# Row maxima turned in 32x32 blocks on VectorE and placed by DMA, with a new start, in a two-layer cross-attention kernel

**Profiler page.** The page is one execution under the profiler, slowest core; times in us unless marked ns, Lnnn a source line. Parts: engine busy times, 40 slices in busy tenths (PEclk is TensorE's granted clock), DMA queues, the critical chain, the costliest instruction groups (busy, mean ns, idle before and its releaser), DMA issues.

```text
span 330.4 us, 6638 instructions
## 1 busy us (share of the span) xinstructions
PE 307.3 (93%) x2404; PEld 177.3 (54%) x2404; DVE 243.6 (74%) x498; ACT 224.7 (68%) x489; POOL 67.9 (21%) x227
## 2 busy tenths in 40 slices
PE   4778889899989999999999999999999999999996
PEld 1534445454544545555556555555464766657674
DVE  6349769669989897898988898889961657557634
ACT  3434676746868785877976596757878677678681
POOL 9224212532322121234212323212220000000000
PEclk9999999999999999999999999999999999999999
DMA  4269422343200000023000121000000000000000
GB/s 144 58 230 285 104 49 58 91 119 73 67 15 2 9 3 0 2 50 95 3 2 2 42 63 41 9 2 16 3 3 0 2 0 2 0 0 2 17 0 33
DMA packets 16880, 14.00 MB, mean 42 GB/s; under 512 B 1872, under 2 KB 15952, under 8 KB 16720
## 3 DMA queue, kind: packets, MB, share of 16 engines
q1 hardware_dynamic: 16848, 13.58, 15.0%
HBM read 4.92 MB, written 0.52 MB: 16 GB/s over the span
## 4 chain that ended last, share of the span: by engine, by line
PE 70%; DVE 11%; ACT 6%; DMA 4%; SPq 3%; issue 3%; POOL 1%; DVEq 0%; POOLq 0%; ACTq 0%
PE ps L1053 12%; PE ps L1013 7%; DVE neg_max L816 6%; PE ps L1036 5%; PE ps L1223 4%; PE ps L1231 4%; PE ps L1209 4%; PE ps L1173 3%; PE ps L1240 3%; PE ps L1193 3%; PE ps L940 3%; PE ps L1032 2%; PE ps L935 2%; PE ps L1117 2%; PE ps L1110 2%
## 5 line engine op out<-in xcount | busy, mean ns | idle before, releaser
L816 DVE TENSOR_REDUCE neg_max<-ps 128x1 f32<-128x512 f32 (+1 forms) x192 | 125.6, 684 | 20.8 <-PE ps L1036 10.5
L647 ACT ACTIVATE probs_t<-ps 128x512 f32<-128x512 f32 x192 | 106.8, 600 | 36.8 <-PE ps L1013 36.1
L1036 PE MATMUL ps<-k_stack_cross,q_stack_cross 64*128 64x512 bf16 x128 | 40.6, 383 | 2.6 <-DMA k_stack_cross<-part_pc 1.6
L570 POOL TENSOR_TENSOR neg_part<-neg_max,zeros 128x4 bf16<-128x4 f32 (+1 forms) x48 | 10.8, 225 | 152.8 <-DVE neg_max L816 152.8
L1013 PE MATMUL ps<-q_stack_cross,k_stack_cross 64*128 64x256 bf16 x256 | 38.2, 273 | 0.8 <-ACT probs_t L647 0.5
L1053 PE MATMUL ps<-probs_t,v_ones_cross 128*32 128x256 f32 x512 | 34.3, 385 | 0.5
L1013 PEld LDWEIGHTS ps<-q_stack_cross,k_stack_cross 64*128 64x128 bf16 x256 | 14.1, 94 | 16.6 <-issue 4.2
L1032 PE MATMUL ps<-k_stack_self,q_stack_self 64*128 64x256 bf16 x128 | 20.6, 273 | 1.0 <-DMA q_stack_self<-part_ps 0.5
L1053 PEld LDWEIGHTS ps<-probs_t,v_ones_cross 128*32 128x32 f32 x512 | 14.0, 109 | 12.8 <-issue 6.8
L1036 PEld LDWEIGHTS ps<-k_stack_cross,q_stack_cross 64*128 64x128 bf16 x128 | 11.1, 93 | 17.2 <-DVE neg_max L816 8.4
L1013 PE MATMUL ps<-q_stack_self,k_stack_self 64*128 64x256 bf16 x128 | 19.1, 273 | 0.9 <-ACT probs_t L647 0.6
(11 more groups left out here) (198 smaller groups left out, 587.4 us busy)
## 6 DMA issues: line engine op xcount, KB each, us to landing
k_stack_cross<-part_pc SPq DMA_DIRECT2D x24, 128.0 KB, 2.5
weights<-w_all SPq DMA_DIRECT2D x1, 1920.0 KB, 9.4
q_stack_self<-part_ps SPq DMA_DIRECT2D x24, 64.0 KB, 2.1
k_stack_self<-part_ps SPq DMA_DIRECT2D x24, 64.0 KB, 2.1
q_stack_cross<-part_qs SPq DMA_DIRECT2D x24, 64.0 KB, 2.0
c_in<-ctx_t SPq DMA_DIRECT2D x4, 256.0 KB, 3.8
weights<-w_all SPq DMA_DIRECT2D x1, 704.0 KB, 4.2
x_in<-x_t SPq DMA_DIRECT2D x4, 128.0 KB, 2.4
```

Of the source, the lines that this page charges most:

```text
L647: nc.scalar.activation(probs_t[:, n // UNIT % 3, n % UNIT, :, :], ps[:, 2 + n % 2, :].rearrange("p (t q) -> p t q", t=2), ACT.Exp, scale=D ...
L816: nc.vector.tensor_reduce(out, src, AX, ALU.max, negate=True).then_inc(ring_done, 1)
L1036: last = mm(ps[:, i % 2, :], q_stack[u][half(h), b % 2, h // 2, p * P:(p + 1) * P], k_stack[u][half(h), b % 2, h // 2, :], start=True, sto ...
```

**Timings so far.**

| | before |
|---|---|
| time, median of 3 | 331.94 us (331.86 to 334.44) |
| profiled execution | 332.13 us, span 330.4 us |
| TensorE products, busy | 307.3 us (93%) |
| VectorE busy | 243.6 us (74%) |
| ScalarE busy | 224.7 us (68%) |
| GpSimd busy | 67.9 us (21%) |
| chain that ended last | PE 70%, DVE 11%, ACT 6%, DMA 4%, SPq 3%, issue 3% |

**Reference program.**

```python
# layer 0, for each batch; H = 16 heads of 8; LQ = 256 queries, 256 (self) or 512 (cross) keys
q = _ln(q, g_sa, b_sa)
q = q + _mha(q, q, q, sa_wq, sa_wk, sa_wv, sa_wo)
q = _ln(q, g_qca, b_qca); k = _ln(k, g_kca, b_kca); v = _ln(v, g_vca, b_vca)
q = q + _mha(q, k, v, ca_wq, ca_wk, ca_wv, ca_wo)
h = _ln(q, g_out, b_out)
x = q + relu(h @ ffn_w1.T + ffn_b1) @ ffn_w2.T + ffn_b2
# inside _mha:
scores = einsum('bhqd,bhkd->bhqk', qh, kh) / sqrt(dh)
attn = softmax(scores, axis=-1)
o = einsum('bhqk,bhkd->bhqd', attn, vh)
# layer 1, on x and the context: self attention, SwiGLU, cross attention, SwiGLU
```

**Modification.** The warm-up products, the split first loads and the keys' first stack transfers from ScalarE's queue are new at the start. For the maxima, GpSimd writes its parts into columns 0 to 5 of 32-column blocks, once a group (not once a unit); VectorE turns the blocks of 32x32; two DMAs put the rows into the query stack; the transposes on TensorE, their ring slots and the merge are gone. The order strings of all engines are new, with scores issued in single steps.

```diff
-NEG_ROWS = slice(NEG_AT, NEG_AT + 2 * STEP + 1, STEP)
+NEG_PARTS = 6
+NEG_ROWS = slice(NEG_AT, P, 3 * STEP)
+BLOCK = 32
-AT_ONCE = [END_UNIT[s] - 1 for s in SEGMENTS[:2] + SEGMENTS[-1:]]
-RING = [x for t in range(TILES) for x in [("max", t)] ... ("turn_max", n) ...]
+GROUP_END = {n: i for i, n in enumerate(n for n, (u, b, g, p) in enumerate(UNITS) if p == T_KEYS[u] // TQ - 1)}
-STREAM = [x for ring in RING for x in [ring] + ...]
-EXPS = [("exp", n) for n in range(TILES)]
+STREAM = [x for t in range(TILES) for x in [("score", t, i) for i in range(products(t))] + [("max", t)]
+          + ([(kind, t // UNIT) for kind in ("neg", "turn_max", "place")] if t % UNIT == UNIT - 1 and t // UNIT in GROUP_END else [])]
+EXPS = [x for n in range(TILES) for x in (("score_t", n, 0), ("score_t", n, 1), ("exp", n))]
+WARM = 23
 ORDER = {
...
 # SP
-            load("x", 0)
-            sp.dma_start(C[:, :], c_all).then_inc(const_loaded, 16)
+            sp.dma_start(C[:, 0:C_MEAN], c_all[:, 0:C_MEAN]).then_inc(centre_loaded, 16)
+            sp.dma_start(C[:, C_MEAN:C_WIDTH], c_all[:, C_MEAN:C_WIDTH]).then_inc(const_loaded, 16)
+            def place(n):
+                u, b, g, _ = UNITS[n]
+                i = GROUP_END[n]
+                sp.wait_ge(neg_flipped, 2 * (i + 1))
+                if i >= 4:
+                    sp.wait_ge(scores_t, UNIT * GROUP_FIRST[i - 4] + 1)
+                for r in range(2):
+                    rows = q_stack[u][NEG_ROWS, b % 2, 2 * g:2 * g + 2, :].rearrange("p s (x r q) -> p s x r q", r=2, q=BLOCK)
+                    sp.dma_start(rows[:, :, :, r, :],
+                                 neg_turned[BLOCK * r:BLOCK * r + NEG_PARTS, i % 2, :, :, :, :].rearrange("p s a x q -> p s (a x) q"))\
+                        .then_inc(neg_placed[i % 4], 16)
 # ACT
+            act.dma_start(x_in[:, :], x_t[:, 0:TQ]).then_inc(x_first_loaded, 16)
+            def first_keys(j):
...
+                for m in range(PRODUCTS):
+                    if K_PART[m] == j:
+                        act.dma_start(k_stack["self"][m:P:STEP, 0, :, :], part["ps"][:, j, TQ:2 * TQ])\
+                            .then_inc(first_keys_stacked, 16)
 # DVE
-            def place(n):
...
-                nc.vector.scalar_tensor_tensor(rows, rows, keep[:, :],
-                                               turned_neg[:, 0:2 * width].rearrange("p (s q) -> p s q", s=2),
-                                               ALU.mult, ALU.add).then_inc(ring_done, 1)
+            def flip(n):
+                i = GROUP_END[n]
+                dve.wait_ge(neg_parted, 4 * (i + 1))
+                if i >= 2:
+                    dve.wait_ge(neg_placed[(i - 2) % 4], 32 * ((i - 2) // 4 + 1))
+                for x in range(2):
+                    nc.vector.transpose(neg_turned[:, i % 2, :, :, x, :].rearrange("p s a q -> p (s a) q"),
+                                        neg_part[HALF * x:HALF * x + HALF, i % 2, :, :, :].rearrange("p s a c -> p (s a) c"))\
+                        .then_inc(neg_flipped, 1)
 # PE
+            def warm(i):
+                if i == 0:
+                    pe.wait_ge(ones_set, 1)
+                for _ in range(2):
+                    mm(ps[:, 4, 0:TQ], ones16[:, 0:P], ones16[:, :], start=True, stop=True)
-            def turn_max(n):
...
-                        last = nc.tensor.transpose(out[:, at:at + P], neg_part[:, n % 2, qt, s, :], ident16[:, :])
-            def exp_scores(n):
...
-                if n % UNIT == 0:
-                    i = n // UNIT + (1 if u == "cross" and p == 0 else 0)
-                    pe.wait_ge(ring_done, RING_AT["turn_max", i] + 1)
+            def score_t(n, kt):
...
+                if n % UNIT == 0 and p == 0 and kt == 0:
+                    i = GROUP_OF[n // UNIT]
+                    pe.wait_ge(neg_placed[i % 4], 32 * (i // 4 + 1))
```

More of the change, by code:

```diff
@@ L85 @@
 END_UNIT = {s: FIRST_UNIT[s] + GROUPS * T_KEYS[s[0]] // TQ for s in SEGMENTS}
-AT_ONCE = [END_UNIT[s] - 1 for s in SEGMENTS[:2] + SEGMENTS[-1:]]
[L91 to L94, removed]
+GROUP_END = {n: i for i, n in enumerate(n for n, (u, b, g, p) in enumerate(UNITS) if p == T_KEYS[u] // TQ - 1)}
+GROUP_OF = [i for i, n in enumerate(GROUP_END) for _ in range(T_KEYS[UNITS[n][0]] // TQ)]
+GROUP_FIRST = [GROUP_OF.index(i) for i in range(len(GROUP_END))]
 CHAINS = {
@@ L129, in attended_steps, with stack_steps @@
     return [("back", u, b), ("wo", u, b)]
+def stack_steps(kind, b):
+    return ([("stack", kind, b, j, side) for j in range(3) for side in "qk"
+             if not (side == "q" and kind == "pc" or side == "k" and (kind == "qs" or (kind, b) == ("ps", 0)))]
+            + ([("rest", 0)] if (kind, b) == ("ps", 0) else [("rest", 1)] if (kind, b) == ("ps", 2) else []))
 def phase_steps(kind, b):
@@ L134, in phase_steps @@
         return (norm_steps("in", b) + [("load", "x", b + 1), ("affine", "in", b), ("proj", kind, b), ("split", kind, b),
-                ("stack", kind, b), ("v", "self", b)])
+                *stack_steps(kind, b)] + [("first_keys", j) for j in range(3) if b == 0] + [("v", "self", b)])
     if kind == "pc":
-        return (([("weights", 0)] if b == 0 else []) + [("proj", kind, b), ("split", kind, b), ("stack", kind, b), ("v", "cross", b)])
+        return (([("weights", 0)] if b == 0 else []) + [("proj", kind, b), ("split", kind, b), *stack_steps(kind, b), ("v", "cross", b)])
     if kind == "cn":
@@ L143, in phase_steps, with products @@
         return (attended_steps("self", b) + norm_steps("mid", b)
-                + [("affine", "mid", b), ("proj", kind, b), ("split", kind, b), ("stack", kind, b)])
+                + [("affine", "mid", b), ("proj", kind, b), ("split", kind, b), *stack_steps(kind, b)])
     return (attended_steps("cross", b) + norm_steps("out", b)
             + [("affine", "out", b), ("up", 0, b), ("up", 1, b), ("down", b)])
-STREAM = [x for ring in RING for x in [ring] + ([("neg", ring[1] // UNIT)] if ring[0] == "max" and ring[1] % UNIT == UNIT - 1 else [])]
-EXPS = [("exp", n) for n in range(TILES)]
+def products(t):
+    return QT if UNITS[t // UNIT][0] == "self" else 1
+STREAM = [x for t in range(TILES) for x in [("score", t, i) for i in range(products(t))] + [("max", t)]
+          + ([(kind, t // UNIT) for kind in ("neg", "turn_max", "place")] if t % UNIT == UNIT - 1 and t // UNIT in GROUP_END else [])]
+EXPS = [x for n in range(TILES) for x in (("score_t", n, 0), ("score_t", n, 1), ("exp", n))]
 WEIGHTED = [x for n, (u, b, g, p) in enumerate(UNITS)
@@ L185 @@
 LANE = ("", "", "_2", "_3")
+WARM = 23
 THREADS = {"A": STREAM, "E": EXPS, "W": WEIGHTED,
            **{c: [step for phase in chain for step in phase_steps(*phase)] for c, chain in CHAINS.items()},
-           "L": LAYER1, "Y": LAYER1_2, "Z": LAYER1_3}
+           "K": [("warm", i) for i in range(WARM)], "L": LAYER1, "Y": LAYER1_2, "Z": LAYER1_3}
 ORDER = {
     "SP": (
-        "CDCGGDDDCGGDDCGCCCCLLYZG"
+        "CCCCGDGGGDADADDDADCDAGGADGDAGCCCDAADDDADDADGDDADCAACDACAGAAAADCCCCCAAACAAAACCCACCCAAALAALYZ"
@@ L329, in vec @@
             return C[:, at:at + 1]
+        centre_loaded = signal("centre_loaded")
+        x_first_loaded = signal("x_first_loaded")
         const_loaded = signal("const_loaded")
@@ L374, in two_layers @@
         neg_parted = signal("neg_parted")
+        neg_flipped = signal("neg_flipped")
+        neg_placed = [signal(f"neg_placed_{i}") for i in range(4)]
         scores_t = signal("scores_t")
@@ L492, in _, with stack @@
             weights(W_FIRST, W_SECOND, w_second_loaded)
-            def stack(kind, b):
+            def stack(kind, b, j, side):
                 n, c = SPLIT_NO[kind, b], CHAIN_OF[kind, b]
                 src, slot = part[kind], b % 2
-                q_at, k_at = (0, TQ) if kind == "ps" else (0, 0)
                 u = "self" if kind == "ps" else "cross"
[L499 to L523, removed]
@@ new lines, in stack @@
+                if (kind, b, j, side) == stack_steps(kind, b)[0][1:]:
+                    if b == 0:
+                        sp.wait_ge(stacks_set[u], 2)
+                    if b:
+                        sp.wait_ge(stacked[kind], 16 * stacked_by(kind, b - 1))
+                    if b >= 2:
+                        sp.wait_ge(scores_t, UNIT * END_UNIT[u, b - 2])
+                    if b >= 2 and kind != "pc":
+                        sp.wait_ge(neg_set, 3)
+                        sp.dma_start(q_stack[u][NEG_AT:P:STEP, slot, :, :], clear[:, :]).then_inc(stacked[kind], 16)
@@ new lines, in stack @@
+                if j == 0:
+                    sp.wait_ge(first_made[c], n + 1)
+                else:
+                    sp.wait_ge(part_made[c], 2 * n + j)
+                for m in range(PRODUCTS):
+                    if side == "q" and Q_PART[m] == j:
+                        sp.dma_start(q_stack[u][m:P:STEP, slot, :, :], src[:, j, 0:TQ]).then_inc(stacked[kind], 16)
+                    if side == "k" and K_PART[m] == j:
```

(110 more changed lines are left out.)

93 lines of the change are left out of this document (43 added, 50 removed).

**Forecast.** The prediction took TensorE to bound the kernel wherever the change acts; 332 - 15 (transposes) - 4 (start) + 3 (placing path) was given as about 314, and 316 us with 2 us for gaps, between 308 and 326 us.

**After the run.** The edit saved 0.58% of the run time.

| | before | after |
|---|---|---|
| time, median of 20 | 332.17 us (331.49 to 335.80) | 330.67 us (328.96 to 334.72) |
| ratio | | 0.9942, 95% interval 0.9921 to 0.9963 |
| profiled execution | 332.13 us, span 330.4 us | 334.72 us, span 332.9 us |
| TensorE products, busy | 307.3 us, 2404 | 307.6 us, 2322 |
| VectorE busy | 243.6 us | 238.0 us |

The kernel is 0.6% faster, 1.9 us, where 316 us was forecast.

What follows compares the result with a forecast made beforehand.

Steps and rivals of the forecast that it cites:

- the 2 us for gaps: Across the engines' reordered streams: gaps that the new orders will hardly avoid, counted as a cost of 2 us.
- TensorE as the limit, 15 us for the transposes: TensorE, 150 to 200 us, almost never idle: taking 128 transposes of the maxima off it saves 15 us.
- Given back on the placing path, 3 us: Block transposes and two transfers before each group's transposed scores: mostly hidden, 3 us exposed at segment starts and last group.
- The start, 4 us: Kernel start: warm-up products speed the first products, stack transfers over two queues land some 3 us earlier; 4 us saved.
- VectorE, no new limit: VectorE loses 27.1 us of merges, gets 64 block transposes of at most 26 us, so doesn't become the limit.
- The other side: Placing transfer behind a stack's issues: TensorE waits 0.7 us in each of 32 groups, giving 335 us; slower by over 1%: 0.07.

**Why the prediction was wrong.**

The outcome is 0.9942 of the time before, 1.9 us, where 16 us were forecast; 330.67 us lies above the range of 308 to 326 us. The direction was right, the size was not. The main cause: taking the transposes and merges away was worth 6.3 us, not 15 us, and TensorE's waiting for the transfers that replace them gave 4.7 us of it back.

The sum was also added wrongly. 332 - 15 - 4 + 3 is 316 us, not 314 us, and with the 2 us for gaps the forecast's own terms give 318 us. That doesn't change the outcome.

**TensorE as the limit, 15 us for the transposes.** The prediction took the 128 transposes' 15.2 us of busy time as 15 us of path, because the engine was busy 49.57 us of 50. This is the step that failed most. With the transposes and VectorE's merges simply left out of the old kernel, and nothing in their place, it took 328.09 us against 334.06 us, 0.981 (0.9744 to 0.9876): 6.3 us. A bf16 transpose of 128 columns shows as busy for 220 ns, but the product behind four in a row can start 0.23 us after the first of them. From start to next start the transposes took 78 ns each, some 10 us in all (an estimate from the 122 of them that a product follows without idle time). Busy time counts the end of a product, which the next one covers. That takes 15 us to 10 us; why no more than 6.3 us (4.1 to 8.5 us) came of it stays open. The Trainium skill says in its page "Trainium Kernel Development and Optimization", section "Performance Expectations", that matmul busy time "is a bad metric for how close a kernel is to roofline, because matmuls are pipelined". The traces agree: the engine was busy 92 to 93% of the span with 2404, 2322 and 2276 products alike.

**Given back on the placing path, 3 us.** Forecast as exposed "mostly at segment starts and in the last group", it is the second part of the cause. The changed kernel with its transposed scores not waiting for the landing (the transfers go to a spare tile) took 0.9802 of the time before, against 0.9942: 4.7 us. By the two intervals this is 1.8 to 7.5 us, so the 3 us may stand as a size. The place was wrong. In the changed kernel's profile TensorE's products wait for placing landings 11 times, 7.0 us, and its weight loads 16 times, 12.7 us, from 31 to 251 us of the span.

**The start, 4 us.** It doesn't show in the kernel's time. Without the warm-up products the changed kernel took 0.9957 (0.9901 to 1.0013), the same within an error of some 3 us. The first maximum is found at 21.5 us in the profiles of the kernel before and of the changed one. In the profile without landing waits, which has the same start, it came at 19.8 us, and without warm-up products at 23.1 us, so the start can bring 1.7 us to this point, and in the changed kernel's own profile brought none. There the first centring product moved from 3.81 to 5.29 us behind the warm-up products, and the clock fell back to its lower level of 1.2 GHz at 16.5 us for 6.8 us, where the profile of the kernel before kept 2.4 GHz once it had it. What brought the fall isn't shown: TensorE had waited 1.56 us shortly before it, and as long in the kernel before without a fall. The Trainium skill, page "TensorE: Matmul & The Clock Gate", section "What's actually happening", has the gate's default state as throttled, with activity releasing it. The rows agree with the release: in the kernel before, the first centring product took 1.22 us and the one at 10.81 us took 0.59 us.

**VectorE, no new limit.** This step held: the 64 block transposes took 19.5 us, 304 ns each, under the bound of 26 us. Each has 64x128 elements, though, and not the 64x256 that the forecast gave it.

**The other side.** The feared case, a transfer behind the stack's issues and 0.7 us of wait in each group, came in part only: in four of 32 groups the placing transfers started 1.1 to 4.6 us after the blocks, in the others at once. The loss is near, though. With the block transposes two maxima later in 24 groups the changed kernel took 355.55 us against 334.06 us. With the new way in the old order of work, as I placed its steps there, it took 397.87 us against 333.44 us, 2.0 us a group. In that run TensorE waited above all for maxima, while VectorE stood idle behind each group's last maximum for GpSimd's split (38.4 us in all), and the clock was at its lower level for 61 us. The forecast counted the reordering as a cost of 2 us; without it the new way lost.

The terms come together: 6.3 us from the transposes and merges, 4.7 us given back for the landings, 0.3 us that is left for start, order and blocks: 1.9 us. This adds differences from two kernels with different orders, and the 0.3 us has an error of some 4 us either way, so the forecast's 4 us for the start less 2 us for the order isn't excluded. What also stays open is how much of the 1.2 us stop before the blocks still lies on the path in the changed kernel.

**What to carry to other kernels.**

Price a product that you take off TensorE by the time from its start to the next product's start, not by its busy time, and take that as a bound from above; here the transposes had 15.2 us of busy time, some 10 us from start to start, and leaving them out together with VectorE's merges gave 6.3 us. When work moves from an engine to a DMA, compare the whole path from the last producer to the first consumer with the lag that the order has there: 5.0 us had to fit where 18 of 32 groups had less. On engines that work in a fixed order, an operation that waits holds up whatever stands behind it. Here the same change cost 64 us in the old order and gained 1.9 us in a new one, and delaying one step a little (23 us slower) showed how little slack the new order had.

**What the runs showed of the hardware.**

- A transfer of 3 KB in runs of 64 bytes took 0.72 to 0.74 us to issue (median of 32), more than the 0.60 us of one of the stack's of 64 or 128 KB: the issue time doesn't follow the bytes.
- Issues from ScalarE's queue stop ScalarE: five of them took 3.26 us, and it computed nothing in the last 2.98 us of these.
- The granted clock fell in the changed kernel's profile at 16.5, 47.3 and 88.2 us (for 6.8, 3.4 and 3.4 us), with the blocks two maxima later seven times, and in the profile of the kernel before not until the end. That profile isn't typical of its kernel: in 17 of 24 other executions of the kernel before the mean clock was 0.985 to 0.995. Waits of TensorE don't tell when it falls: before 47.3 us the engine had waited 1.68 us, but in the 8 us before 88.2 us never longer than 0.3 us, and the kernel before waited 1.63 us in front of 65.55 us without a fall.
